# Reordering the shared product's drains, the low parts of h and one step of TensorE in a graph layer

**Profiler page.** The page is one execution under the profiler, slowest core; times in us unless marked ns, Lnnn a source line. Parts: engine busy times, 40 slices in busy tenths (PEclk is TensorE's granted clock), DMA queues, the critical chain, the costliest instruction groups (busy, mean ns, idle before and its releaser), DMA issues.

```text
span 846.5 us, 14680 instructions
## 1 busy us (share of the span) xinstructions
PE 797.4 (94%) x4952; PEld 439.5 (52%) x4952; DVE 619.8 (73%) x996; ACT 464.8 (55%) x558; POOL 212.7 (25%) x283
## 2 busy tenths in 40 slices
PE   3999999997999999999999999999999999999998
PEld 1544656543455555555555555555555555555554
DVE  7999577998777676767676767666767676767674
ACT  4899826544455554646464646464646464655550
POOL 3889440024003030303030303030303030303030
PEclk9999999998999999999999999999999999999999
DMA  9999920115322322223231314141414141313012
GB/s 355 408 408 410 407 100 2 50 35 200 114 100 76 109 92 99 100 87 111 75 123 68 130 56 140 46 137 48 141 45 143 42 145 50 139 59 131 20 76 100
DMA packets 29549, 109.51 MB, mean 129 GB/s; under 512 B 3408, under 2 KB 3536, under 8 KB 28496
## 3 DMA queue, kind: packets, MB, share of 16 engines
q1 hardware_dynamic: 29520, 109.13, 34.2%
HBM read 75.56 MB, written 33.55 MB: 129 GB/s over the span
## 4 chain that ended last, share of the span: by engine, by line
PE 60%; DVE 12%; ACT 11%; issue 10%; POOL 4%; DMA 1%; DVEq 1%; ACTq 0%; POOLq 0%; SPq 0%
PE psum L1442 39%; PE psum L1433 9%; PE psum L1452 6%; ACT region_a L727 3%; ACT region_a L723 3%; ACT region_a L628 2%; PE psum L1305 1%; PE psum L1223 1%; POOL rn L478 1%; POOL tt L491 1%; PE psum L1377 1%; DVE tt L987 1%; DVE region_a L979 1%; DVE s L1151 1%; DVE s L1167 1%
## 5 line engine op out<-in xcount | busy, mean ns | idle before, releaser
L1442 PE MATMUL psum<-tt,aop 128*128 128x512 f16 x1092 | 245.3, 382 | 4.8 <-DVE gout L1053 4.8
L1442 PE MATMUL psum<-tt,region_a 128*128 128x512 f16 x1092 | 247.6, 379 | 0.0
L1442 PEld LDWEIGHTS psum<-tt,aop 128*128 128x128 f16 x1092 | 106.4, 98 | 127.2 <-issue 8.8
L554 POOL TENSOR_TENSOR cache<-cache 128x256 f32<-128x256 f32 x56 | 40.7, 728 | 502.2 <-ACT cache L738 502.2
L1442 PEld LDWEIGHTS psum<-tt,region_a 128*128 128x128 f16 x1092 | 106.2, 98 | 116.2
L746 ACT ACTIVATE s<-psum 128x512 f32<-128x512 f32 x28 | 16.7, 597 | 155.4 <-PE psum L1433 155.4
L1079 DVE TENSOR_TENSOR region_a<-region_a 128x1024 f16<-128x1024 f32 x56 | 68.6, 1226 | 29.9 <-ACT region_a L727 29.9
L1053 DVE SCALAR_TENSOR_TENSOR gout<-psum,w_back,xring 128x512 f32<-128x512 f32 x106 | 78.8, 744 | 8.3 <-PE psum L1442 8.3
L1433 PE MATMUL psum<-w,region_a 128*128 128x128 f16 x1344 | 84.2, 219 | 0.0
L1433 PEld LDWEIGHTS psum<-w,region_a 128*128 128x128 f16 x1344 | 79.7, 98 | 7.7
L1062 DVE SCALAR_TENSOR_TENSOR gout<-psum,w_back,gout 128x512 f32<-128x512 f32 x55 | 41.1, 749 | 57.1 <-PE psum L1442 56.7
(11 more groups left out here) (168 smaller groups left out, 1056.2 us busy)
## 6 DMA issues: line engine op xcount, KB each, us to landing
xring<-in_x_dram SPq DMA_DIRECT2D x96, 512.0 KB, 6.0
out_dram<-gout SPq DMA_DIRECT2D x55, 512.0 KB, 3.0
region_a<-in_x_dram SPq DMA_DIRECT2D x32, 512.0 KB, 9.7
region_a<-in_L_gnn_gumbel_dram SPq DMA_DIRECT2D x3, 1024.0 KB, 12.1
out_dram<-cache SPq DMA_DIRECT2D x6, 512.0 KB, 3.0
gout<-in_L_gnn_gumbel_dram SPq DMA_DIRECT2D x2, 1024.0 KB, 13.1
xring<-in_L_gnn_gumbel_dram SPq DMA_DIRECT2D x2, 1024.0 KB, 17.9
tt<-in_L_gnn_gumbel_dram SPq DMA_DIRECT2D x1, 1024.0 KB, 16.2
```

The costliest lines, as they stand in the source:

```text
L1442: mm = nc.tensor.matmul(bank, a[:, j * P:(j + 1) * P], tt[:, t, part, j, :], start=(opens and j == 0 and a is hi and part == 0), stop=(j = ...
```

**Timings so far.**

- measured, median of 3: 848.27 us
- the profiled execution's own time: 848.33 us
- its span in the trace: 846.5 us
- granted TensorE clock, mean share of full speed: 0.996
- busy: TensorE, VectorE, ScalarE, GpSimd: 94%, 73%, 55%, 25%
- chain that ended last: TensorE, VectorE, ScalarE: 60%, 12%, 11%

**Computes.**

```python
def reference(x, adj, bias, gumbel):          # x: 64 x 128 x 1024 fp32
    h = relu(layernorm(x))                    # over the 1024 nodes
    xs = mean over the batch of h; sim = (cosines(xs) + 1) / 2        # 1024 x 1024
    A = (sim + gumbel[:, 0]) > (1 - sim + gumbel[:, 1])
    nmask = clip(A + A.T + eye); common = nmask @ nmask.T
    Wn = normalised(A * common**2 / common.max(), where linked and common > 1)   # 1024 x 1024
    xw = einsum('nbt,to->nbo', h, weight)     # weight: the 128 x 128 input adj
    return x + einsum('sd,sbt->dbt', Wn, xw) + bias
```

**Change tried.** On VectorE, in an odd pair that shares, the second product's drain and the drain of shared step 2 come before both low parts of h instead of after them, and the drain of step 6 comes before the low part of S1. On TensorE, shared step 3 follows the first half of the weight product instead of preceding it. GpSimd's high and low parts of the quarter blocks wait for product 23 (the fourth pair's second) instead of 14 (the end of the second pair). The tile `a12_even` moves to the place of the kept entry 7, and ScalarE's first write of `a12_copy` no longer waits for the quarter's low parts.

```diff
-        a12_even = cache[:, 2 * N:3 * N].bitcast(fp16).rearrange("p (d h n) -> p d h n", d=2, h=2)
+        a12_even = cache[:, 7 * N:8 * N].bitcast(fp16).rearrange("p (d h n) -> p d h n", d=2, h=2)
 ...
             t_sub_sum(t4, b21, t2)
-            pool.wait_ge(prod_done, 14)
+
+            pool.wait_ge(prod_done, 23)
             pool.wait_ge(tsub_made, 4)
 ...
                 if u % 2 == 0:
-                    if isinstance(n, int) and n == AHEAD:
-                        act.wait_ge(tsub_lo, 4)
-                    else:
+                    if not (isinstance(n, int) and n == AHEAD):
                         act.wait_ge(sub_lo, 2 * n - 8)
 ...
                 first_of(p, 1, x, x0, out0, 0)
+
+                steps_first = shared and u % 2 == 1
+                if steps_first:
+                    first_of(p, 2, z_bank, x1, out1, 1)
+                    sub_out(it, u, 2, z_sub, 1, 1, drained, 7 * p + 1)
                 if streamed:
                     low_h(m, 0)
                 if opening:
                     low_op(2, 5, op_rest(0, OP_S3, 1), s_3, op_rest(0, OP_S3, 0))
-                first_of(p, 2, z_bank, x1, out1, 1)
+                if not steps_first:
+                    first_of(p, 2, z_bank, x1, out1, 1)
 ...
-                if shared and u % 2:
-                    sub_out(it, u, 2, z_sub, 1, 1, drained, 7 * p + 1)
                 first_of(p, 3, x, x0, out0, 1)
 ...
                     nc.vector.tensor_tensor(s_2, s_1, a11, ALU.subtract).then_inc(s_made, 1)
+                if steps_first:
+                    sub_out(it, u, 6, x_sub, 1, 0, drained, 7 * p + 1)
+                if n is not None:
                     low_sum(OP_S1, s_1)
                 if not shared:
                     second_of(p, 6, y_bank, out0, 0, 1)
-                elif u % 2:
-                    sub_out(it, u, 6, x_sub, 1, 0, drained, 7 * p + 1)
-                else:
+                elif u % 2 == 0:
                     sub_out(it, u, 1, x_sub, 0, 0, drained, 7 * p + 1)
 ...
                 product(x, *rest(OP_S2), T_2, False)
-                if shares:
-                    pe.wait_ge(sub_lo, it * 8 + (4 * (u // 2) - 6))
-                    pe.wait_ge(sub_drained, before + 2)
-                    sub_product(x_sub, s_of(1), t_of(1), False)
                 if streamed:
 ...
                     xw_streamed(m, 0)
+                if shares:
+                    pe.wait_ge(sub_lo, it * 8 + (4 * (u // 2) - 6))
+                    pe.wait_ge(sub_drained, before + 2)
+                    sub_product(x_sub, s_of(1), t_of(1), False)
```

**After the run.** Change in run time: -3.6%.

The kernel after takes 817.26 us (median of 4 runs, 817.04 to 817.65) against 848.07 us before beside it: ratio 0.9638, 95% interval 0.9621 to 0.9654, that is 29.3 to 32.1 us off. The span in the trace went from 846.5 to 815.2 us, TensorE's busy share from 94% to 97%, VectorE's from 73% to 76%.

What follows compares the result with a forecast made beforehand. The prediction took TensorE to set the pace from the fifth pair on. Its terms, 22.7 + 2.6 + 3.0 = 28.3 us off 848.3, gave 820.0 us, range 817.5 to 825.5.

Steps and rivals of the forecast that it cites:

- The hole at the third shared step: Odd pairs, TensorE behind the wide product: idle until VectorE's late drain; closing 1.75 us in 13 pairs saves 22.7 us.
- The feared other side: Odd pairs: first low part, behind two drains, delays the weight product by more than the hole; 851 us, slower 0.01.
- The drain of step 6: Odd pairs, VectorE: drained before a 0.7 us low part, the last shared step starts 0.2 us earlier; 2.6 us off.
- GpSimd's work in the third pair: Third pair: it lengthens four VectorE sums while TensorE waits 4.78 us; moved to the fourth pair, about 3.0 us off.

**Why the prediction was right about the holes and wrong about the wait in the third pair.**

The kernel went from 848.07 to 817.26 us; forecast were 820.0 us, with 817.5 as the lowest. The step that failed is the price of the wait in the third pair: 3.0 us were forecast, as if only the wait got shorter, and the traces show 5.5 us, because the matmuls behind the long wait had run at half clock.

**The main cause of the gain is the drain of the shared product's step 2 on VectorE, which now runs ahead of the two low parts of h.** Before, it started 3.6 us after its step was done (703.38 against 699.74) and TensorE stood still for it in each of 13 odd pairs; now it ends (674.85) 1.9 us before the wide product hands over and 3.2 us before the step it frees. With this order of VectorE kept and TensorE's order put back, the kernel took 816.87 us, and no hole was left in these 13 pairs.

- **The hole at the third shared step, 13 x 1.75 = 22.7 us: right.** From the fourth pair to the last shared step TensorE became 25.76 us faster; less the 2.98 us of the next point, 22.8 us are left for this one, 1.75 us a pair. The feared other side, a first low part of h that comes late for the weight product and makes the kernel slower (851 us, for which no working was given), did not come about: it ends 0.76 us ahead of it, where 0.8 us were forecast.
- **The drain of step 6, 13 x 0.2 = 2.6 us: right, and a little small.** With that drain alone put back, the last shared step started 0.21 us late in each pair; from the fourth pair to the last shared step that was 2.98 us, and the kernel took 820.08 us, 2.8 us more.
- **GpSimd's work in the third pair, 3.0 us: this is the step that failed; the move is worth 5.5 us in the traces.** Its first half was right: the four lengthened sums of VectorE came back to 0.68 or 0.69 us each, and TensorE's wait fell from 4.78 to 1.67 us, 3.1 us. The sum stopped at the end of the wait, as if the matmuls behind it went on at the same speed. They did not: after 4.78 us without work TensorE's granted clock was 0.50, and a product of 24 matmuls took 7.72 us instead of 5.34. After 1.67 us without work the clock stayed at 1.00. That is 2.38 us more, the larger part by far of the 2.7 us by which the forecast missed. The row of 60 matmuls that took 15.49 us was in the trace of before, beside rows whose matmuls take 5.34 for 24 (13.1 us for 60); it was read for its wait and not for its length.
- That the half clock comes from the wait is shown by a run in which the wait kept its end and TensorE was given 20 matmuls without use inside it: the clock was 1.00, the 60 matmuls took 13.11 us, and the kernel took 845.70 us against 847.49 beside it. How much of the half clock an execution pays differs, so the medians give 1.8 us for it and the traces 2.38. That the whole 5.5 us belong to the quarter's parts is shown by moving them alone: 19.96 instead of 25.46 us from the third to the fourth pair, and 842.75 us against 847.49, which is 4.7 us by the medians (3.7 to 6.5).
- The forecast let the two orders stand as one step and gave TensorE's new order no price. It has none here: without it the time is the same. By itself, with VectorE left as before, it took the kernel to 830.93 us, because 1.34 us of weight product then lie in a hole of 1.75 us. In the kernel after, TensorE's order only moves slack, and gives no time: the drain of step 2 ends 3.2 us ahead of its step instead of 1.9, the first low part 0.76 us ahead of the weight product instead of 1.42.
- **The moved work collides again, at no cost.** In the fourth pair GpSimd's four copies took 4.12 us instead of 2.75, and VectorE's second low part of h 1.62 instead of 1.23 us; the latter was due only with the second half of the weight product at 232.68, and it was done at 227.46. The parts were finished at 232.39, 30.9 us before the first step that takes them.

The range was too narrow at its low end: it had room for smaller gains and next to none for a larger one, though the longest wait in the rows had a follow-up cost that the rows themselves showed.

The Trainium skill bears on the missed term. Its page "TensorE: Matmul & The Clock Gate", Part 1 on the HAM clock gate, says that "the default state is throttled, and activity releases the throttle", with 1.2 and 2.4 GHz as the two levels. The traces agree: 0.50 was granted after 4.78 us of idleness, 1.00 when the same stretch was filled with matmuls.

A wait of 10.6 us in the first part of the kernel before (11.0 us after), in which the profile's clock stands at 1.00 throughout, is followed by slow instructions too: weight loads that start 0.85 us apart, and then 0.43. It costs this comparison nothing, as both kernels reach the third pair at 198.4 us; but it shows that a slow stretch is to be looked for in the durations, and not only in the clock's rows.

**What to carry to other kernels.**

A wait is not priced by its own length alone: look at the duration of the instructions right behind it, because a matmul row that is longer than its like is part of the wait's price (here 2.4 us on top of 4.8). On an engine that runs its work in program order, a short drain that frees a bank for the pacing engine goes ahead of long work that is due later; check then what slack the long work has left (here 0.76 us). If two changed orders, each on its own engine, aim at one hole, find out which closes it before counting both.

**What the runs showed of the hardware.**

While GpSimd made the quarter's low parts, VectorE's `tensor_tensor` with both operands in SBUF was lengthened, but its drains, which read one operand from PSUM, were not. VectorE's timeline of before in that stretch:

```profile
201.89 1.64 DVE L974 TENSOR_TENSOR aop<-s,aop 128x512 f16<-128x512 f32 x1
203.46 1.64 DVE L1044 TENSOR_TENSOR s<-cache 128x512 f32<-128x512 f32 x1
205.02 1.40 DVE L1003 SCALAR_TENSOR_TENSOR gout<-psum,w_back,xring 128x512 f32<-128x512 f32 x2
206.34 1.44 DVE L974 TENSOR_TENSOR aop<-s,aop 128x512 f16<-128x512 f32 x1
```

and of the same instructions after, with GpSimd idle:

```profile
201.43 0.69 DVE L973 TENSOR_TENSOR aop<-s,aop 128x512 f16<-128x512 f32 x1
202.03 0.68 DVE L1043 TENSOR_TENSOR s<-cache 128x512 f32<-128x512 f32 x1
202.64 1.40 DVE L1002 SCALAR_TENSOR_TENSOR gout<-psum,w_back,xring 128x512 f32<-128x512 f32 x2
```

The two drains took 1.40 us both times. GpSimd is lengthened too: its four subtractions (L541 below) took 5.83 us beside those sums and 4.50 us in the fourth pair, and its four copies 2.75 us in the third pair and 4.12 us in the fourth. GpSimd's timeline of after:

```profile
223.81 4.12 POOL L538 CAST cache<-cache 128x512 f16<-128x512 f32 x4 [48.48 <-PE psum L1446]
227.89 4.50 POOL L541 TENSOR_TENSOR cache<-cache 128x512 f16<-128x512 f32 x4
```

The Trainium skill's page "SBUF — State Buffer", section "SBUF: two separate sides", says that VectorE and GpSimd contend for a shared pair of ports, on VectorE's side among others when an instruction has two SBUF inputs and GpSimd's reads SBUF, and that the one that comes second is blocked for the whole instruction. The lengthened sums and the unchanged drains agree with the first of these. What no run here shows is how the two take turns inside the stretch.
